# Float8 rounding spread over six experts, and one rotary tile moved to GpSimd

### Which function is being tuned?

```python
x = x + 0.5 * _L0_ffn_ref(_layernorm(x), gate_weight, wi, wo)          # 8 experts, first expert stage
x = x + _L0_attn_ref(_layernorm(x), W_attn, W_out, b_out)              # rotary attention, 4 sequences of 512
x = x + 0.5 * _L0_ffn_ref(_layernorm(x), gate_weight, wi, wo)          # the same weights, second expert stage
x = x + 0.5 * _L1_ffn_ref(_layernorm(x), gate_w, up_w, down_w, ...)    # float8 feed-forward
x = x + _L1_attn_ref(_layernorm(x), Wq, Wk, Wv, Wo)                    # window attention
x = x + 0.5 * _L1_ffn_ref(_layernorm(x), gate_w, up_w, down_w, ...)

# expert stage: at most C = 320 tokens of each expert
h = jnp.einsum('ech,ehi->eci', dispatch_data, wi)      # 256 -> 1024
h = jax.nn.gelu(h, approximate=False)
expert_out = jnp.einsum('eci,eih->ech', h, wo)         # 1024 -> 256

# float8 feed-forward: weights rounded to float8 and back
wq = w.astype(jnp.float8_e4m3fn).astype(x.dtype)

# rotary attention, q and k
rot = jnp.concatenate([-x2, x1], axis=-1)
return t * cos + rot * sin
```

### Which lines change?

In the second expert stage the lists of VectorE and of the DMA queue are written out for all eight experts instead of a loop for the middle ones. Piece i of the rounding belongs to expert i + 1: its steps 0 to 3 stand behind the splits of hidden chunks 3, 4, 5 and 6, one each, and steps 4 and 5 stand behind the low part of the next expert's tokens. The matrix `down` is loaded at expert 3 instead of expert 6. In rotary attention GpSimd rotates the fourth tile of the first sequence, after a quarter of its gathers, with buffers of its own.

```diff
-def round_to_float8(nc, own, src, step, dst):
+def round_to_float8(nc, own, k, src, step, dst):
...
-    own.link(nc.vector.tensor_scalar(step.bitcast(I32), src.bitcast(I32), 0x7F800000, None, ALU.bitwise_and))
-    own.link(nc.vector.tensor_scalar(step, step, least, 1.5 * 2.0 ** (23 - bits), ALU.max, ALU.mult))
-    own.link(nc.vector.tensor_tensor(src, src, step, ALU.add))
-    own.link(nc.vector.tensor_tensor(src, src, step, ALU.subtract))
-
-    own.link(nc.vector.tensor_scalar(step, src, beyond, 0.0, ALU.mult, ALU.mult))
-    return nc.vector.tensor_tensor(dst, src, step, ALU.add)
+    own.wait()
+    if k == 0:
+        own.mark(nc.vector.tensor_scalar(step.bitcast(I32), src.bitcast(I32), 0x7F800000, None, ALU.bitwise_and))
+    if k == 1:
+        own.mark(nc.vector.tensor_scalar(step, step, least, 1.5 * 2.0 ** (23 - bits), ALU.max, ALU.mult))
+    if k == 2:
+        own.mark(nc.vector.tensor_tensor(src, src, step, ALU.add))
+    if k == 3:
+        own.mark(nc.vector.tensor_tensor(src, src, step, ALU.subtract))
+    if k == 4:
+        own.mark(nc.vector.tensor_scalar(step, src, beyond, 0.0, ALU.mult, ALU.mult))
+    if k == 5:
+        return nc.vector.tensor_tensor(dst, src, step, ALU.add)
...
-            PIECES = [("gate", 0, 0), ("gate", 1, 1), ("up", 0, 1), ("up", 1, E - 2), ("down", 0, E - 2), ("down", 1, E - 1)]
+            PIECES = [("gate", 0), ("gate", 1), ("up", 0), ("up", 1), ("down", 0), ("down", 1)]
+            FIRST = 1
...
-                if prepare and isinstance(e, int) and e == E - 2:
+                if prepare and e == FIRST + 2:
...
                     nc.vector.tensor_tensor(h_l[:, c, :], hg[:, c, :], f32(h_h[:, c, :]),
                                             ALU.subtract).then_inc(s["h_split"], 1)
+                    if prepare and 3 <= c < 7:
+                        round_piece(e - FIRST, c - 3)
                 if not (isinstance(e, int) and e == E - 1):
                     slots_lo(e + 1)
-                if prepare and isinstance(e, int):
-                    for i, (_, _, at) in enumerate(PIECES):
-                        if at == e:
-                            round_piece(i)
+                if prepare:
+                    for k in (4, 5):
+                        round_piece(e - FIRST, k)
...
-            in_pairs(dve, E, expert)
+            if prepare:
+                for e in range(E):
+                    expert(e, e // 2, e % 2)
+            else:
+                in_pairs(dve, E, expert)
...
             deviations(0)
-            for q in range(1, 4):
+            moe.gather(1)
+            pool.wait_ge(s["cs_in"], 16)
+            rotate(*here, 0, NT - 1)
+            key_columns(*here, 0, NT - 1)
+            query_columns(*here, 0, NT - 1)
+            for q in range(2, 4):
                 moe.gather(q)
...
-                    for j in range(NT):
+                    for j in range(NT - 1):
                         rotate(*here, 0, j)
                         key_columns(*here, 0, j)
                         query_columns(*here, 0, j)
```

More of the change, by code:

```diff
@@ L253, in expert @@
                              ys[0:LASTW, 2, :]).then_inc(s["y_out"], 16)
-            in_pairs(sp, E, expert)
+            if prepare:
+                for e in range(E):
+                    expert(e, e // 2, e % 2)
+            else:
+                in_pairs(sp, E, expert)
             sp.wait_ge(s["y_out"], 32 * E)
@@ L432, in slots_lo, with round_piece @@
                 last.then_inc(s["xs_lo"], 1)
-            def round_piece(i):
-                n, part, _ = PIECES[i]
+            def round_piece(i, k):
+                if i not in range(len(PIECES)):
+                    return
+                n, part = PIECES[i]
                 src, dst = raw_weight(n), prepare[n][1]
@@ L438, in round_piece @@
                 step = spare[:, size["gate"] + size["up"]:][:, 0:size[n] // 2].rearrange("p (k c) -> p k c", k=half)
[L439 to L442, removed]
+                if k == 0:
+                    dve.wait_ge(r_in[n], 16)
+                    wait(dve, r_done, i)
+                at = slice(part * half, (part + 1) * half)
+                last = round_to_float8(nc, rounds, k, src[:, at, :], step, dst[:, at, :])
+                if k == 5:
+                    last.then_inc(r_done, 1)
             rounds = Chain(dve, s["round"])
@@ L727, in rotary_attention_phase @@
         qk = mem.sb("qk", [P, NT, NQK], F32)
-        turn = mem.sb("turn", [P, NH + NKV, 2, HALF], F32)
-        straight = mem.sb("straight", [P, NH + NKV, DK], F32)
-        rope = mem.sb("rope", [P, NH + NKV, DK], F32)
+        turning = [tuple(mem.sb(f"{n}{i}", shape, F32) for n, shape in (
+            ("turn", [P, NH + NKV, 2, HALF]), ("straight", [P, NH + NKV, DK]), ("rope", [P, NH + NKV, DK]))) for i in range(2)]
         V = mem.sb("V", [P, 2, NT, NKV, DV], F32)
@@ L775, in rotate @@
         def rotate(eng, ops, own, b, j):
+            turn, straight, rope = turning[ops is nc.vector]
             eng.wait_ge(s["tev"], turn_of(b, f"F{KD + 2 * j}") + 1)
@@ L795, in key_columns @@
         def key_columns(eng, ops, own, b, j):
-            k_rope = rope[:, NH:, :]
+            k_rope = turning[ops is nc.vector][2][:, NH:, :]
             if b:
@@ L809, in query_columns @@
             to = qst[:, b % 2, j].rearrange("p q f c -> p (q f) c")
-            q_rope = rope[:, 0:NH, :]
+            q_rope = turning[ops is nc.vector][2][:, 0:NH, :]
             own.link(ops.tensor_copy(to[:, :, 0:2 * DK].rearrange("p h (r c) -> p h r c", r=2),
@@ L906, in evacuate @@
                 if b and n >= KD and n % 2 == 0:
-                    act.wait_ge(s["rot"], NT * (b - 1) + (n - KD) // 2 + 1)
+                    act.wait_ge(s["rot"], NT if b == 1 else NT * (b - 1) + (n - KD) // 2 + 1)
                 nc.scalar.activation(dst, ring[:, bank_of("T", b, name), 0:width], ACT.Copy).then_inc(s["tev"], 1)
```

### What does the profiler show before the change?

One profiled execution on the slowest core, in us unless ns is written; L12 is line 12 of the kernel. 1 busy time (PEld: TensorE's weight loads), 2 busy tenths in 40 slices (PEclk: granted clock), 3 DMA queues, 4 the chain that ended last, 5 costly groups with the idle time before them and its releaser, 6 DMA issues. The chain is left out here.

```text
span 1478.8 us, 22897 instructions
## 1 busy us (share of the span) xinstructions
PE 1291.2 (87%) x7893; PEld 1004.8 (68%) x7902; DVE 916.9 (62%) x1801; ACT 705.8 (48%) x1610; POOL 737.8 (50%) x655
## 2 busy tenths in 40 slices
PE   5799938998998999985779938978999999999798
PEld 5699833443543443445779836758899999999677
DVE  6365658766666667636676867744656656555565
ACT  3355324545435535422335504437666666666543
POOL 5545444975855865445445525464533233324143
PEclk9999967999999999995889969989999999999999
DMA  7355130000000000004344312011000000000201
GB/s 282 117 165 189 39 100 1 0 1 1 0 1 1 1 1 1 1 0 171 128 149 150 105 48 96 1 57 58 29 1 2 1 0 0 0 1 1 69 15 44
DMA packets 51264, 74.95 MB, mean 51 GB/s; under 512 B 4032, under 2 KB 42080, under 8 KB 51168
## 3 DMA queue, kind: packets, MB, share of 16 engines
q1 hardware_dynamic: 48096, 65.30, 13.5%
q0 software_dynamic: 3072, 8.39, 1.8%
HBM read 57.17 MB, written 16.52 MB: 50 GB/s over the span
## 5 line engine op out<-in xcount | busy, mean ns | idle before, releaser
L855 POOL TENSOR_TENSOR gqa_PS<-gqa_PT 128x512 f32<-128x512 f32 x128 | 160.6, 1277 | 149.8 <-ACT gqa_PT L916 91.9
L959 DVE TENSOR_REDUCE gqa_M<-gqa_A_ps 128x2 f32<-128x1024 f32 x126 | 153.0, 1215 | 68.4 <-PE gqa_A_ps L1107 68.0
L916 ACT ACTIVATE gqa_PT<-gqa_ring 128x512 f32<-128x512 f32 x256 | 139.1, 601 | 90.0 <-PE gqa_ring L1115 83.4
L1402 POOL TENSOR_TENSOR win_E<-win_E,win_inverse 128x512 f32<-128x512 f32 x64 | 66.6, 1041 | 212.4 <-DVE win_inverse L1536 212.4
L285 POOL TENSOR_TENSOR moe_wi_l<-moe_wi_raw,moe_wi_h 128x2048 fp32r<-128x2048 f32 x16 | 74.3, 4642 | 124.3 <-ACT moe_wi_h L319 124.3
L1126 PE MATMUL gqa_V_ps<-gqa_PT,gqa_V 128*64 128x512 f32 x512 | 127.1, 617 | 6.2 <-DVE gqa_sumT L969 4.7
L1441 ACT ACTIVATE win_E<-win_S_ps,win_negmax 128x128 f32<-128x128 f32 x256 | 90.4, 365 | 83.7 <-DVE win_negmax L1532 83.7
L460 DVE CAST moe_h_h<-moe_hg 128x320 fp32r<-128x320 f32 x128 | 67.0, 524 | 79.1 <-ACT moe_hg L336 78.8
L1832 POOL TENSOR_TENSOR ffn_f_l<-ffn_f,ffn_f_h 128x512 fp32r<-128x512 f32 x48 | 62.3, 1300 | 83.3 <-ACT ffn_f_h L1855 83.3
L336 ACT ACTIVATE moe_hg<-moe_bank 128x320 f32<-128x320 f32 x128 | 56.0, 438 | 71.8 <-PE moe_bank L551 70.9
L562 PE MATMUL moe_bank<-moe_h_h,moe_wo_h 128*128 128x320 f32 x256 | 83.3, 326 | 6.9 <-DVE moe_h_l L461 6.9
(11 more groups left out here) (287 smaller groups left out, 3936.1 us busy)
## 6 DMA issues: line engine op xcount, KB each, us to landing
moe_wi_raw<-in_L_ffn_wi SPq DMA_DIRECT2D x16, 1024.0 KB, 5.7
moe_wo_raw<-in_L_ffn_wo SPq DMA_DIRECT2D x16, 1024.0 KB, 8.4
moe_xg<-slots SPq DMA_DIRECT2D x16, 256.0 KB, 7.7
expert_rows<-moe_ys SPq DMA_DIRECT2D x16, 256.0 KB, 2.2
slots<-moe_h_l SPq DMA_DIRECT2D x5, 512.0 KB, 8.6
all_X<-in_L_attn_x SPq DMA_DIRECT2D x4, 512.0 KB, 5.8
win_raw<-in_L_attn_Wo SPq DMA_DIRECT2D x8, 256.0 KB, 2.8
out<-all_X SPq DMA_DIRECT2D x3, 512.0 KB, 3.6
```

What stands on the lines that cost most here:

```text
L855: nc.gpsimd.tensor_tensor(PS[:, i, f, :], PT[:, f, 2 * i, :], PT[:, f, 2 * i + 1, :], ALU.add).then_inc(s["add"], 1)
L916: nc.scalar.activation(PT[:, f, k, :], ring[:, bank_of("S", g, k, f), :], ACT.Exp, scale=SCALE).then_inc(s["ex"], 1)
L959: nc.vector.tensor_reduce(M[:, j, p, :], first_scores(g, j)[:, :, 0:L], AX.X, ALU.max).then_inc(s["mx"], 1)
L1402: nc.gpsimd.tensor_tensor(E[:, t % 2, :, :], E[:, t % 2, :, :], inverse[:, t % 2, :].unsqueeze(2).to_broadcast([P, BLK * PAIRS, KEYS]), AL ...
```

### How long did it take before?

| what | value |
|---|---|
| time, median of 3 runs | 1486.28 us (1484.19 to 1489.39) |
| profiled execution: time, span | 1480.53 us, 1478.8 us |
| mean granted TensorE clock | 0.943 |
| busy share: PE, DVE, ACT, POOL | 87%, 62%, 48%, 50% |
| second expert stage: starts of GpSimd's `wi_l` subtraction | 723.61, 742.50, 768.35, 786.49, 802.99, 819.49, 835.84 us |
| TensorE waits for VectorE there, over 1 us | 7.6, 2.3 and 6.6 us |
| spacing of matmuls of the second product at full and at half clock | 0.146 and 0.267 us |
| first 15 of them behind the last wait | 0.267 us apart |
| the six rounding steps, median on VectorE | 0.56, 0.56, 0.96, 0.96, 0.56, 0.96 us |

### Faster or slower?

New time over old: 1.0046, so close to no change.

The changed kernel takes 1492.63 us (median of 10 runs, 1484.91 to 1495.84) against 1485.86 us for the kernel before (10 runs). The ratio is 1.0046, 95% interval 1.0030 to 1.0062: slower by 6.8 us, with 4.5 to 9.2 us inside the interval.

The account below looks back on a forecast made before the run. The prediction took TensorE to set the pace in the second expert stage, 16.5 us per undisturbed expert, stopping only for late VectorE splits. It summed 1486.3 + 9 - 1 = 1494 us, range 1480 to 1501.

Parts of the forecast that it names:

- What the old placement lost: Second expert stage: late splits from the old rounding cost about 21 us above 16.5 us per expert, the most to win.
- Where the splits meet GpSimd: Second expert stage: seventh chunk's cast starts behind GpSimd's subtraction; TensorE waits 7.3 us, restarts at half clock, about 9 us.
- Three slow experts of six, alternating: Second expert stage: three bad experts at about 9 us, 0 to 1.5 us for each other; 28 to 32 us.
- net term of 9 us: Second expert stage: 28 to 32 us lost against 21, a loss of 7 to 11 us, entered as 9 us.
- The rotary tile: Rotary stage: fourth tile costs VectorE 3.2 us before the key transposes; moving it to GpSimd takes 1 us off.
- The sum: Whole kernel: 1486.3 + 9 - 1 = 1494 us, range 1480 to 1501; slower by over 0.3% had chance 0.65.

### Why was the prediction right, and where it was off?

**Main cause.** The change put four rounding steps, about 3.1 us, between VectorE's splits of the hidden chunks, and that pushed splits behind the start of GpSimd's two weight subtractions of 4.6 us each. VectorE operations whose operands all lie in SBUF stand still for the length of a GpSimd subtraction. In three of six experts a late cast took 4.68 us instead of 0.32 us and the subtraction after it 4.67 us instead of 0.49 us, or two others in its place, and TensorE stood for 6.4 to 7.4 us. These experts took 25.2 to 26.3 us instead of 16.5 us. The stage lost 28.0 us that way, where the old placement lost 21.9 us: 6.15 us more, against 6.8 us in the times. The rotary tile, moved in the same change, took 0.7 us off in the traces, so the traces of these two kernels add up to about 5.5 us. The kernels with one part of the change each differ by 7.6 us in this stage, which would make 6.9 us. Both lie inside the interval of the times, 4.5 to 9.2 us, and the traces don't fix the size any closer. Experiments separate the parts. With GpSimd's subtractions mostly left out and all of VectorE's work kept, no split came late and the kernel took 1458.4 us, ratio 0.9825 to the kernel before. With the rounding part alone the ratio was 1.0048 (1.0025 to 1.0070), with the rotary part alone 0.9990 (0.9968 to 1.0012), which shows neither gain nor loss.

The Trainium skill, in "SBUF — State Buffer", section "SBUF: two separate sides", states that VectorE and GpSimd share one pair of ports under a lock that an instruction keeps to its end, against VectorE operations in a two-port mode or, where the GpSimd operation reads SBUF, with two SBUF inputs. The traces agree: casts, scalar operations and two-input subtractions in SBUF took 4.2 to 5.3 us beside GpSimd, and the token subtraction that reads PSUM took its usual 0.88 us for two while GpSimd was running.

Point by point:

- *What the old placement lost.* The prediction took about 21 us: 13.4 us from three old expert periods longer than 16.5 us, the rest from the 6.6 us wait behind the seventh expert and the half-clock matmuls that followed. Against the clean periods and the clean tail measured since, it was 21.9 us. Right to 0.9 us.
- *Where the splits meet GpSimd.* It said that the seventh cast would stand until one subtraction ended and its low split until the next, with TensorE waiting 7.3 us. Measured 7.41, 7.40 us in two of three experts; in the first, the cast slipped in ahead of GpSimd and the wait came in two parts, 2.40 and 3.99 us. TensorE did come back at half clock: behind the wait of 7.41 us the matmuls started 0.267 us apart instead of 0.146, and the granted clock was 0.81 over the next 9.9 us; in the first of the three it was 0.50 over as long. Right in kind and size.
- *Three slow experts of six, alternating.* It said 9 us each and 0 to 1.5 us for the others. Measured 8.9, 8.7, 9.8 us and 0, 0.4, 0.3 us; in a clean expert the last split started 0.5 us before GpSimd. The prediction added this up to 28 to 32 us, though its own terms make 27 to 31.5 us; it came to 28.0 us. Its net term of 9 us, the middle of 7 to 11 us, was therefore too large: the stage lost 6.15 us more than before, and 7.6 us when the two kernels with one part of the change each are compared. That is the mis-sized term, because it took the middle of a range whose upper part needed the clean experts to lose something, and took the old loss 0.9 us too small.
- *The rotary tile.* It said 1 us won, since both engines hold each other up. Measured 0.7 us to the key transposes, of the 3.2 us taken off VectorE: a pair of rope additions took 1.18 us beside GpSimd and 0.49 us alone.
- *The sum.* Predicted +8 us; the medians give +6.8 us, with 4.5 to 9.2 us inside the interval. Time predicted 1494 us, measured 1492.6 us. The traced terms make +5.5 us or +6.9 us, by which pair of traces is taken; that the time came within 1.4 us is in part luck.

**What the change could have won.** Neither of the two new placements won anything of the 21.9 us that the old one loses; whether another would is not shown. With one whole piece per expert behind the splits the kernel took 1485.5 us, ratio 1.0004 (0.9987 to 1.0022), and the stage 140.9 us, with the old placement 140.6 us: TensorE gaps of 7.6, 6.6 and 2.3 us had become five of about 3 us. My expectation for that run was wrong, because it left out that TensorE's next token transposes wait for a VectorE copy behind the second split.

### What carries over to other kernels?

Before small steps are put into the gaps of an engine, look at what the other engine does at the end of each gap: here 3 us of extra work met 9.2 us of GpSimd subtractions, and the critical operation behind it waited for all of them. Judge the slack of such a list by the distance from the last critical operation to the next GpSimd start (0.8 us here), not by VectorE's busy share. Where such an overlap can't be avoided, shorter GpSimd instructions cut the wait, at the price of a longer GpSimd list. With each subtraction of the changed kernel cut into four parts, the longest wait fell from 7.4 to 3.6 us, one subtraction took 6.2 us instead of 4.6 us, and the kernel 1483.5 us, ratio 0.9985 (0.9968 to 1.0003) to the kernel before: what the change had lost, and no more.

### What did the hardware show that I had not expected?

When both engines have work waiting, they take turns instruction by instruction. With subtractions of 128x2048, VectorE got in one operation per 4.6 us; with 128x512, one per 1.4 to 2.1 us, and GpSimd's four parts stretched from 4.9 us, where VectorE was idle, to 6.2 us and more. In these two runs the turns go by instructions on both sides, not by how much work each has.
